# An attention and feed-forward block on eight cores: first tiles loaded in quarters and normalised in halves, a new order of the first twelve slots, and products of zeros on TensorE while it waits

## The chip, the cores and the metric

The kernel runs on the 8 cores of one Trainium2 chip. Each core has its own engines: TensorE (PE in the profile; its weight loads are PEld), VectorE (DVE), ScalarE (ACT), GpSimd (POOL) and SyncE (SP), and 16 DMA engines. They run their own instruction streams in order and wait for each other by semaphores. The cores don't talk to each other: each has half of the rows of one of four sequences. The metric is the device time in microseconds of the slowest core.

## The reference

```python
# x: (4, 2048, 2048) f32; 16 heads of 128; one key head and one value head for all
xn = layernorm(x)
q = (xn @ Wq).reshape(4, 2048, 16, 128); k = xn @ Wk; v = xn @ Wv
scores = einsum('bihd,bjd->bhij', q, k) / sqrt(128)        # causal
attn = softmax(where(j <= i, scores, -inf))
a = einsum('bhij,bjd->bihd', attn, v).reshape(4, 2048, 2048) @ Wo + bo
f = (silu(xn @ w_gate.T) * (xn @ w_up.T)) @ w_down.T       # hidden size 8192
return x + a + f
```

## The kernel before

A core has 1024 rows of its own ("own": 8 tiles of 128 rows, t = 0 to 7) and needs keys and values of the other 1024 rows of the sequence too ("oth": tiles 8 to 15). A tile of x (128 x 2048, f32, 1 MB) is loaded into `y_sb`, where the output is summed up later. It becomes `xnT`, normalised and transposed in bf16, in these steps:

- VectorE, `moments(t)`: four `bn_stats` of 512 columns (L714), `bn_aggr` (L717), plus epsilon (L719).
- GpSimd, `rstd(t)`: power -0.5 (L379). VectorE, `shift(t)`: the mean times that (L723).
- ScalarE, `normalise(t)`: one activation over 2048 columns into bf16 (L605), semaphore `a_xn`.
- TensorE, `transposes(t)`: two halves of 8 products with the identity (L434), into two PSUM buffers. There are two pairs of those, for even and odd tiles.
- The copies into `xnT`, both called `xnt_out(t)`: VectorE the first half (L727), ScalarE the second (L610).

The matrix products are cut into **slots**. A slot is 16 products of 512 columns (L504, `group(j)`) that contract the 2048 input channels of one chunk of weights (2048 x 128) with four tiles; it fills one of the four PSUM banks of `ring`. `part(j, lo, hi)` (L489) does a slot for tiles lo to hi - 1 only, so that it can begin ahead of the other tiles. The first 16 slots are gate, up, gate, up ... for four chunks each: slots 0 to 7 take chunks 0 to 7 with tiles 0 to 3, slots 8 to 15 the same chunks with tiles 4 to 7. A gate slot is followed by a tanh on ScalarE (L636) and a multiply on VectorE (L739), an up slot by a multiply on VectorE into `hact` (L743); both are called `after_group(j)`. They free the slot's bank. Behind slots 13 and 15 stand the keys and values of the own rows (L465, L472), then the first down projection, `back("down", 0)` (L554), and the regular rest: 16 rounds of gate and up slots with a down projection each, the attention worked in between the slots.

The chunks (1 MB in f32, 512 KB as bf16 in SBUF) are loaded by GpSimd's queue in the order of its program: the first two wait for tile 1's landing, others stand behind `rstd(1)`, `rstd(2)` and `rstd(3)`, and chunks 4 to 7 go out together. The tiles are loaded by SyncE's queue: 0 to 3 at once, 4 and 5 when chunk 3 has landed, 6 and 7 when chunk 5 has. The first weights for keys and values (`wkv_sb`) go out behind `rstd(5)`, the first down weights behind `rstd(7)`.

Every engine's program is written out by hand in this order; nothing reorders it. TensorE's opening is

```python
transposes(0); transposes(1); transposes(2)
part(0, 0, 2); transposes(3); part(0, 2, 4)
for j in range(1, 6): group(j)
transposes(4); group(6); transposes(5); group(7)
part(8, 4, 6); part(9, 4, 6)
transposes(6); transposes(7)
part(8, 6, 8); part(9, 6, 8)
group(10); group(11)
```

## Time and profile before

| | |
|---|---|
| median of three runs | 1764.97 us (1764.06 to 2065.5) |
| profiled execution | 1763.81 us |
| its spans, cores 0 to 7 | 1760.7, 1761.9, 1762.1, 1759.1, 1760.2, 1761.6, 1760.7, 1761.8 us |
| mean granted TensorE clock | 0.998 or 0.999 on every core |
| TensorE busy (core 2) | 1724.3 us, 98% of the span |
| VectorE, ScalarE, GpSimd busy | 58%, 21%, 7% |
| moved by DMA | 184.23 MB, 105 GB/s |

The span runs from a core's first instruction to its last; the profiled execution's time is 1.7 us above the longest span, that of core 2. All rows below are core 2's unless they name another. Busy time of TensorE says little of its pace: a product of 512 columns takes 216 ns from start to start at 2.4 GHz and twice that at 1.2 GHz. The granted clock of a stretch stands in the column PEclk (1.00 is 2.4 GHz, 0.50 is 1.2 GHz); in the first 29 us it stands at 1.00 while the products run at half pace, so there the pace has to be read from the products' own lengths.

### The profile page before, as it was taken

To read this page: it belongs to the slowest core of one execution; us is meant where nothing else is said; L and a number is where in the kernel's file an instruction comes from. 1 tells how busy PE (TensorE), PEld (TensorE's weight loads), DVE (VectorE), ACT (ScalarE), POOL (GpSimd) and SP (SyncE) were. 2 spreads that over 40 slices of the span, in tenths; PEclk is the share of its full clock that TensorE was granted. 3 is DMA by queue.
4 is the path that set the end of the run, shared out by engine and by line. 5 is a ranking of instruction groups with operands and counts; after the bars stand their busy time and mean duration, and the time that the engine had idled before them with its cause. 6 is when DMAs were issued, how large, how long until landed. Compare 5 with 4: busy or idle time off the path is not lost.

```text
span 1761.9 us, 25812 instructions; the slowest of 8 cores (1759.1 to 1762.1 us)
## 1 busy us (share of the span) xinstructions
PE 1724.3 (98%) x8784; PEld 833.9 (47%) x8784; DVE 1027.3 (58%) x1864; ACT 370.1 (21%) x726; POOL 128.5 (7%) x246
## 2 busy tenths in 40 slices
PE   5799999999999999999999999999999999999998
PEld 3455544444444444444444444444444444444443
DVE  3446444666556677467667575577666735555625
ACT  3313303222232211331221314311213110000000
POOL 1110100000000000001000000000000000000100
PEclk9999999999999999999999999999999999999999
DMA  9857455756576576478356574775565655533514
GB/s 208 200 87 154 97 95 74 123 92 103 98 111 112 87 115 106 68 117 136 71 85 116 84 124 80 113 115 97 82 98 99 105 107 96 96 59 61 96 26 191
DMA packets 190445, 184.23 MB, mean 105 GB/s; under 512 B 157808, under 2 KB 157936, under 8 KB 187120
## 3 DMA queue, kind: packets, MB, share of 16 engines
q0 software_dynamic: 32400, 118.50, 42.0%
q1 hardware_dynamic: 157632, 63.99, 17.4%
q8 instruction: 75, 1.23, 0.3%
q14 instruction: 50, 0.41, 0.1%
q10 hardware_dynamic: 288, 0.10, 0.0%
HBM read 254.90 MB, written 8.39 MB: 149 GB/s over the span
## 4 chain that ended last, share of the span: by engine, by line
PE 95%; DMA 3%; DVE 1%; ACT 0%; issue 0%; POOL 0%; SPq 0%; DVEq 0%; ACTq 0%; POOLq 0%
PE ring L504 54%; PE ring L554 31%; PE score L519 4%; PE avps L532 4%; DMA y_sb<-x_own 2%; DMA gu_ring<-wu_l 1%; DVE ln_st L714 1%; PE ring L489 0%; PE score L452 0%; PE score L456 0%; PE score L472 0%; PE score L465 0%; DVE stats L758 0%; ACT probs L655 0%; PE avps L434 0%
## 5 line engine op out<-in xcount | busy, mean ns | idle before, releaser
L504 PE MATMUL ring<-xnT,gu_ring 128*128 128x512 bf16 x4560 | 1020.0, 379 | 0.0
L504 PEld LDWEIGHTS ring<-xnT,gu_ring 128*128 128x128 bf16 x4560 | 444.9, 98 | 516.9 <-issue 1.4
L791 DVE TENSOR_TENSOR y_sb<-y_sb,ring 128x512 f32<-128x512 f32 x640 | 436.1, 687 | 107.6 <-PE ring L554 106.0
L554 PE MATMUL ring<-wd_sb,hact 128*128 128x512 bf16 x2048 | 444.8, 379 | 0.6 <-DVE y_sb L791 0.6
L554 PEld LDWEIGHTS ring<-wd_sb,hact 128*128 128x128 bf16 x2048 | 200.1, 98 | 242.6 <-issue 1.6
L655 ACT ACTIVATE probs<-score,stats 128x1024 bf16<-128x1024 f32 (+2 forms) x192 | 172.0, 896 | 588.6 <-DVE stats L755 588.6
L755 DVE TENSOR_REDUCE stats<-score 128x1 f32<-128x1024 f32 (+3 forms) x128 | 131.1, 1024 | 128.0 <-PE score L519 121.3
L752 DVE TENSOR_TENSOR score<-score,mask_sb 128x256 f32<-128x256 f32 x128 | 55.3, 432 | 197.7 <-PE score L519 197.7
L636 ACT ACTIVATE gated<-ring 128x512 f32<-128x512 f32 x128 | 76.3, 596 | 423.5 <-PE ring L504 418.8
L739 DVE SCALAR_TENSOR_TENSOR gated<-gated,ring 128x512 f32<-128x512 f32 x128 | 87.4, 683 | 124.0 <-ACT gated L636 124.0
L743 DVE SCALAR_TENSOR_TENSOR hact<-gated,ring 128x512 bf16<-128x512 f32 x128 | 87.6, 684 | 96.8 <-PE ring L504 96.2
L554 PE MATMUL ring<-wd_sb,qaT 128*128 128x512 bf16 x512 | 111.2, 379 | 0.0
L519 PE MATMUL score<-kT,qaT 128*128 128x512 bf16 (+1 forms) x320 | 93.5, 357 | 1.9 <-ACT probs L655 1.9
L366 POOL DMA_DIRECT2D gu_ring<-wg_l x64 | 34.3, 536 | 657.2 <-PE ring L504 584.2
L554 PEld LDWEIGHTS ring<-wd_sb,qaT 128*128 128x128 bf16 x512 | 50.1, 98 | 60.4
L532 PE MATMUL avps<-probsT,v_sb 128*128 128x256 bf16 x576 | 73.3, 273 | 0.1
L532 PEld LDWEIGHTS avps<-probsT,v_sb 128*128 128x128 bf16 x576 | 56.1, 98 | 16.6 <-issue 2.7
L758 DVE TENSOR_REDUCE stats<-score 128x1 f32<-128x256 f32 (+3 forms) x64 | 52.8, 825 | 6.6
L374 POOL DMA_DIRECT2D wd_sb<-wd_l x64 | 33.8, 529 | 293.0 <-PE ring L554 293.0
L519 PEld LDWEIGHTS score<-kT,qaT 128*128 128x128 bf16 x320 | 30.0, 98 | 43.3 <-issue 10.7
L366 POOL DMA_DIRECT2D gu_ring<-wu_l x64 | 33.9, 529 | 220.9 <-PE ring L504 176.9
L654 ACT ACTIVATE stats<-stats 128x1 f32<-128x1 f32 x64 | 18.9, 296 | 134.2 <-DVE stats L760 134.2
(64 smaller groups left out, 499.1 us busy)
## 6 DMA issues: line engine op xcount, KB each, us to landing
gu_ring<-wg_l POOLq DMA_DIRECT2D x64, 512.0 KB, 6.5
gu_ring<-wu_l POOLq DMA_DIRECT2D x64, 512.0 KB, 7.6
wd_sb<-wd_l POOLq DMA_DIRECT2D x64, 512.0 KB, 7.3
y_sb<-x_own SPq DMA_DIRECT2D x8, 1024.0 KB, 14.9
probsT<-x_oth SPq DMA_DIRECT2D x8, 1024.0 KB, 6.3
gu_ring<-wq_l POOLq DMA_DIRECT2D x16, 512.0 KB, 5.8
wd_sb<-wo_l POOLq DMA_DIRECT2D x16, 512.0 KB, 7.1
y<-y_sb SPq DMA_DIRECT2D x7, 1024.0 KB, 3.9
```

The source lines that it names most:

```text
L366: E.dma_start(out=gu_ring[:, n % N_CHUNK * 2048:(n % N_CHUNK + 1) * 2048], in_=chunk_src[n]).then_inc(d_gu[n % N_CHUNK], 16)
L504: mm = E.matmul(out, w[:, dc * 128:(dc + 1) * 128], xnT[:, dc * 1024 + th * 512: dc * 1024 + (th + 1) * 512], start=(dc == 0), stop=(dc == ...
L519: mm = E.matmul(score2[:, lo:hi], qa(sub.head, sub.tk), kT[:, sub.key0 + lo: sub.key0 + hi], start=True, stop=True)
L532: mm = E.matmul(avps[:, 0:256], v_sb[:, jt * 128:(jt + 1) * 128], pair_T(pair)[:, jt, :, :], start=(jt == 0), stop=(jt == n - 1))
L554: mm = E.matmul(out, lhs, wd_sb[:, es * 2048 + i * 512: es * 2048 + (i + 1) * 512], start=(i == 0), stop=(i == 3))
L636: E.activation(gated[:, (n - 1) % 2 * 512:((n - 1) % 2 + 1) * 512], ring[k % N_RING], AF.Tanh, scale=0.5).then_inc(a_tanh, 1)
L655: E.activation(prob(sub), score2[:, 0:sub.cols], AF.Exp, bias=negm(sub), accum_out=zsum(sub)).then_inc(a_exp, 1)
L739: E.scalar_tensor_tensor(buf, buf, 1.0, ring[k % N_RING], ALU.add, ALU.mult).then_inc(v_ring, 1)
L743: E.scalar_tensor_tensor(hact[:, hq * 1024 + th * 512: hq * 1024 + (th + 1) * 512], buf, 0.5, ring[k % N_RING], ALU.mult, ALU.mult).then_i ...
L752: E.tensor_add(diagonal, diagonal, mask_sb[:, :]).then_inc(v_mask, 1)
L755: E.reduce_max(negm(sub), score2[:, 0:sub.cols], axis=AX.X, negate=True).then_inc(v_max, 1)
L791: E.tensor_add(ysl, ysl, ring[k % N_RING]).then_inc(v_ring, 1)
```

## The change

- **Quarters.** Tiles 0 to 3 are loaded in four DMAs of 512 columns each, with a semaphore each (`d_first`), and VectorE takes the statistics of a quarter when it has landed. The first quarter's statistics of the next tile stand ahead of the shift of the tile before.
- **Halves.** ScalarE normalises every tile in two activations of 1024 columns, and TensorE waits for each half alone (`a_xn` counts halves now).
- **Products of zeros.** VectorE clears 512 columns of `hact` first of all. TensorE multiplies these zeros into bank 3 of the ring, which nothing else uses yet: 44 products of 512 columns ahead of tile 0, 10 ahead of tile 1 and 10 ahead of tile 2.
- **Order.** Slot 1 is split in parts like slot 0. Slots 2 to 7 then run with tile 4's transposes between 6 and 7; slots 8 to 11 are done tile by tile, in 16 products of 128 columns each, with the next tile's transposes between slots 10 and 11. VectorE and ScalarE follow that order.
- **Loads.** Tile 4 still waits for chunk 3; tiles 5, 6 and 7 wait for chunk 6. The weights for keys and values go out behind `rstd(6)`.

```diff
         def sync_program(E):
-            for t in range(NT):
-                if t >= 4:
-                    E.wait_ge(d_gu[3 + (t - 4) // 2 * 2], 16)
+
+            for t in range(4):
+                for i in range(4):
+                    E.dma_start(out=x_tile(t)[:, i * 512:(i + 1) * 512],
+                                in_=x_own_d[t * 128:(t + 1) * 128, i * 512:(i + 1) * 512]).then_inc(d_first[t][i], 16)
+
+            for t in range(4, NT):
+                E.wait_ge(d_gu[3 if t == 4 else 6], 16)
                 E.dma_start(out=x_tile(t), in_=x_own_d[t * 128:(t + 1) * 128, :]).then_inc(d_own[t], 16)
...
+            def idle_products(n):
+
+                for _ in range(n):
+                    E.matmul(ring[3], hact[:, 0:128], hact[:, 0:512], start=True, stop=True)
+
+            E.wait_ge(v_zero, 1)
+            idle_products(44)
             transposes(0)
+            idle_products(10)
             transposes(1)
+            idle_products(10)
             transposes(2)
             part(0, 0, 2)
             transposes(3)
+            part(1, 0, 2)
             part(0, 2, 4)
-            for j in range(1, 6):
+            part(1, 2, 4)
+            for j in range(2, 7):
                 group(j)
             transposes(4)
-            group(6)
-            transposes(5)
             group(7)
-            part(8, 4, 6)
-            part(9, 4, 6)
-            transposes(6)
-            transposes(7)
-            part(8, 6, 8)
-            part(9, 6, 8)
-            group(10)
-            group(11)
+            for t in range(4, NT):
+                for j in range(8, 11):
+                    part(j, t, t + 1)
+                if t + 1 < NT:
+                    transposes(t + 1)
+                part(11, t, t + 1)
...
-                E.activation(xn_nat(t), x_tile(t), AF.Identity,
-                             bias=ln(t, 29), scale=ln(t, 28)).then_inc(a_xn, 1)
+                for half in range(2):
+                    E.activation(xn_nat(t)[:, half * 1024:(half + 1) * 1024],
+                                 x_tile(t)[:, half * 1024:(half + 1) * 1024], AF.Identity,
+                                 bias=ln(t, 29), scale=ln(t, 28)).then_inc(a_xn, 1)
...
+            E.memset(hact[:, 0:512], 0.0).then_inc(v_zero, 1)
+            for i in range(4):
+                quarter(0, i)
+            variance(0)
+            quarter(1, 0)
             shift(0)
```

TensorE's opening before, up to slot 0's second half (the products into `turn`, `avps` and `score` are transposes, those into `ring` with `gu_ring` slots):

```order
L434 MATMUL turn<-id_sb,probs 128x128 x8
L434 MATMUL avps<-id_sb,probs 128x128 x8
L434 MATMUL score<-id_sb,probs 128x128 x16
L434 MATMUL turn<-id_sb,kT 128x128 x8
L434 MATMUL avps<-id_sb,kT 128x128 x8
L489 MATMUL ring<-xnT,gu_ring 128x256 x16
L434 MATMUL score<-id_sb,v_sb 128x128 x16
L489 MATMUL ring<-xnT,gu_ring 128x256 x16
```


and now, the row of 48 being slot 1's first half and the second halves of slots 0 and 1:

```order
L578 MATMUL ring<-hact 128x512 x44
L441 MATMUL turn<-id_sb,probs 128x128 x8
L441 MATMUL avps<-id_sb,probs 128x128 x8
L578 MATMUL ring<-hact 128x512 x10
L441 MATMUL score<-id_sb,probs 128x128 x16
L578 MATMUL ring<-hact 128x512 x10
L441 MATMUL turn<-id_sb,kT 128x128 x8
L441 MATMUL avps<-id_sb,kT 128x128 x8
L496 MATMUL ring<-xnT,gu_ring 128x256 x16
L441 MATMUL score<-id_sb,v_sb 128x128 x16
L496 MATMUL ring<-xnT,gu_ring 128x256 x48
```


Three blocks of products of zeros are new, and slot 1 starts ahead of tiles 2 and 3.

TensorE's stretch with tiles 4 to 7, before (the first row holds slots 1 to 5, the last one slots 10 and 11 with 12 and 13):

```order
L504 MATMUL ring<-xnT,gu_ring 128x512 x80
L434 MATMUL turn<-id_sb,probs 128x128 x8
L434 MATMUL avps<-id_sb,probs 128x128 x8
L504 MATMUL ring<-xnT,gu_ring 128x512 x16
L434 MATMUL score<-id_sb,probs 128x128 x16
L504 MATMUL ring<-xnT,gu_ring 128x512 x16
L489 MATMUL ring<-xnT,gu_ring 128x256 x32
L434 MATMUL turn<-id_sb,kT 128x128 x8
L434 MATMUL avps<-id_sb,kT 128x128 x8
L434 MATMUL score<-id_sb,v_sb 128x128 x16
L489 MATMUL ring<-xnT,gu_ring 128x256 x32
L504 MATMUL ring<-xnT,gu_ring 128x512 x64
```


and now (the first row is slots 2 to 6, the last one slot 11 with tile 6 and slots 8 to 11 with tile 7):

```order
L511 MATMUL ring<-xnT,gu_ring 128x512 x80
L441 MATMUL turn<-id_sb,probs 128x128 x8
L441 MATMUL avps<-id_sb,probs 128x128 x8
L511 MATMUL ring<-xnT,gu_ring 128x512 x16
L496 MATMUL ring<-xnT,gu_ring 128x128 x48
L441 MATMUL score<-id_sb,probs 128x128 x16
L496 MATMUL ring<-xnT,gu_ring 128x128 x64
L441 MATMUL turn<-id_sb,kT 128x128 x8
L441 MATMUL avps<-id_sb,kT 128x128 x8
L496 MATMUL ring<-xnT,gu_ring 128x128 x64
L441 MATMUL score<-id_sb,v_sb 128x128 x16
L496 MATMUL ring<-xnT,gu_ring 128x128 x80
```


Slot 7 and a quarter each of slots 8, 9 and 10 now stand between tile 4's and tile 5's transposes, and slots 8 to 11 go tile by tile.

VectorE's order from tile 4's statistics on, before (`y_sb` statistics are those of tiles 4 and 5; the rows that write `gated` and `hact` are the multiplies of gate and up slots; `TENSOR_SCALAR` is once epsilon, once the shift):

```order
L714 BN_STATS ln_st<-y_sb 128x6 x4
L717 BN_AGGR ln_st<-ln_st 128x2
L719 TENSOR_SCALAR ln_st<-ln_st 128x1
L723 TENSOR_SCALAR ln_st<-ln_st 128x1
L743 SCALAR_TENSOR_TENSOR hact<-gated,ring 128x512
L714 BN_STATS ln_st<-y_sb 128x6 x4
L717 BN_AGGR ln_st<-ln_st 128x2
L719 TENSOR_SCALAR ln_st<-ln_st 128x1
L723 TENSOR_SCALAR ln_st<-ln_st 128x1
L739 SCALAR_TENSOR_TENSOR gated<-gated,ring 128x512
```


and now, from behind tile 4's `bn_stats` to slot 7's multiply, which stands ahead of tile 5's shift:

```order
L733 BN_AGGR ln_st<-ln_st 128x2
L735 TENSOR_SCALAR ln_st<-ln_st 128x1
L766 SCALAR_TENSOR_TENSOR hact<-gated,ring 128x512
L746 TENSOR_SCALAR ln_st<-ln_st 128x1
L762 SCALAR_TENSOR_TENSOR gated<-gated,ring 128x512
L766 SCALAR_TENSOR_TENSOR hact<-gated,ring 128x512
L762 SCALAR_TENSOR_TENSOR gated<-gated,ring 128x512
L750 COPY xnT<-turn 128x8x128
L740 BN_STATS ln_st<-y_sb 128x6 x4
L733 BN_AGGR ln_st<-ln_st 128x2
L735 TENSOR_SCALAR ln_st<-ln_st 128x1
L766 SCALAR_TENSOR_TENSOR hact<-gated,ring 128x512
```


The multiplies of slots 4, 5 and 6 and the copy of tile 4 (`xnT<-turn`) have moved ahead of tile 5's statistics, and slot 3's multiply ahead of tile 4's shift.

## Rows read from the trace of the kernel before

**Rows 1.** Page, chain that ended last: share of the span by engine

```profile
PE 95%; DMA 3%; DVE 1%; ACT 0%; issue 0%; POOL 0%; SPq 0%; DVEq 0%; ACTq 0%; POOLq 0%
```

**Rows 2.** Stretches, core 2: start:end, length, busy us per engine, PEclk, DMA, GB/s

```profile
112.09:1757.00 1644.91, 1641.12 (x8195) 783.23 (x8192) 983.47 (x1777) 335.44 (x696) 115.04 (x217) 1.00 0.58 99
```

**Rows 3.** Timeline, TensorE: start us, us, line, operation, xcount, idle before

```profile
15.80 1.01 PE L434 MATMUL turn<-id_sb,probs 128*128 128x128 bf16 x8 [15.80 <-ACT probs L605]
...
26.11 3.37 PE L489 MATMUL ring<-xnT,gu_ring 128*128 128x256 bf16 x16
...
33.36 17.43 PE L504 MATMUL ring<-xnT,gu_ring 128*128 128x512 bf16 x80
...
56.75 1.05 PE L434 MATMUL score<-id_sb,probs 128*128 128x128 bf16 x16 [1.61 <-ACT probs L605]
...
65.45 5.32 PE L489 MATMUL ring<-xnT,gu_ring 128*128 128x256 bf16 x32 [4.19 <-DVE xnT L727]
...
73.82 3.65 PE L489 MATMUL ring<-xnT,gu_ring 128*128 128x256 bf16 x32 [1.27 <-ACT xnT L610]
77.31 13.98 PE L504 MATMUL ring<-xnT,gu_ring 128*128 128x512 bf16 x64
```

**Rows 4.** Chain of waits, pieces in order of time: start us, us, what

```profile
1.07 8.06 DMA y_sb<-x_own
...
21.42 10.67 DMA gu_ring<-wu_l
...
32.59 17.29 DMA y_sb<-x_own
...
94.74 3.57 PE score L472 x64
...
139.88 0.45 PE turn L434 x8
```

**Rows 5.** DMA issues, windows 13.0:13.5, 25.6:25.9, 26.2:26.4, 26.7:26.9, 32.0:32.5; us to landing

```profile
gu_ring<-wg_l POOLq DMA_DIRECT2D x1, 512.0 KB, 9.3
...
gu_ring<-wg_l POOLq DMA_DIRECT2D x1, 512.0 KB, 9.4
...
gu_ring<-wu_l POOLq DMA_DIRECT2D x1, 512.0 KB, 13.5
...
gu_ring<-wg_l POOLq DMA_DIRECT2D x1, 512.0 KB, 19.7
...
y_sb<-x_own SPq DMA_DIRECT2D x1, 1024.0 KB, 11.5
```

**Rows 6.** Timeline, VectorE and ScalarE (columns as rows 3)

```profile
9.23 2.47 DVE L714 BATCH_NORM_STATS2 ln_st<-y_sb 128x6 f32<-128x512 f32 x4 [9.23 <-DMA y_sb<-x_own]
...
43.81 2.47 DVE L714 BATCH_NORM_STATS2 ln_st<-y_sb 128x6 f32<-128x512 f32 x4 [1.89 <-DMA y_sb<-x_own]
...
47.90 0.69 DVE L743 SCALAR_TENSOR_TENSOR hact<-gated,ring 128x512 bf16<-128x512 f32 x1
48.09 2.09 ACT L605 ACTIVATE probs<-y_sb,ln_st 128x2048 bf16<-128x2048 f32 x1 [6.97 <-DVE ln_st L723]
...
56.24 0.99 ACT L610 COPY xnT<-avps 128x1024 bf16<-128x1024 bf16 x1
```

**Rows 7.** DMA issues, the stores in 1745:1762: count, KB each, us to landing

```profile
y<-y_sb SPq DMA_DIRECT2D x3, 1024.0 KB, 3.9
y<-y_sb SPq DMA_DIRECT2D x4, 256.0 KB, 3.7
```

**Rows 8.** Tile y_sb, its loads' issues: ns min/median/max, first to last start

```profile
L329 SPq DMA_DIRECT2D y_sb<-x_own x8: 328/420/1288, 1.1 to 40.2; - x8
```

**Rows 9.** Timeline, TensorE of core 3

```profile
55.83 1.05 PE L434 MATMUL score<-id_sb,probs 128*128 128x128 bf16 x16 [2.13 <-ACT probs L605]
56.72 5.30 PE L504 MATMUL ring<-xnT,gu_ring 128*128 128x512 bf16 x16
```

**Rows 10.** Stretch of core 3, columns as rows 2

```profile
58.00:60.00 2.00, 2.00 (x6) 0.73 (x5) 2.00 (x4) 1.88 (x1) 0.00 (x0) 0.50 1.02 201
```

More of the change, by code:

```diff
@@ L297, in build_nc @@
         d_const, d_bo, d_wkv = sem("d_const"), sem("d_bo"), sem("d_wkv")
-        d_own = [sem(f"d_own{t}") for t in range(NT)]
+        d_own = {t: sem(f"d_own{t}") for t in range(4, NT)}
+        d_first = [[sem(f"d_first{t}_{i}") for i in range(4)] for t in range(4)]
         d_oth = [sem("d_oth0"), sem("d_oth1")]
@@ L383, in gpsimd_program @@
             rstd(0)
-            E.wait_ge(d_own[1], 16)
+            E.wait_ge(d_first[1][3], 16)
             load_chunk(0)
@@ L397, in gpsimd_program @@
             rstd(5)
+            rstd(6)
             E.dma_start(out=wkv_sb, in_=wkv_d).then_inc(d_wkv, 16)
-            rstd(6)
             rstd(7)
@@ L429, in transposes @@
                 for half in range(2):
+                    E.wait_ge(a_xn, 2 * t + half + 1)
                     if t >= 2:
@@ L677, in scalar_program @@
             after_group(4)
-            normalise(5)
+            after_group(6)
             xnt_out(4)
-            normalise(6)
-            after_group(6)
-            xnt_out(5)
-            normalise(7)
-            xnt_out(6)
-            xnt_out(7)
+            for t in range(5, NT):
+                normalise(t)
+                xnt_out(t)
             after_group(8)
@@ L803, in after_slot @@
                     bias(C.bias_at[j])
-            moments(0)
-            shift(0)
-            for t in range(3):
-                moments(t + 1)
-                xnt_out(t)
-                shift(t + 1)
+            E.memset(hact[:, 0:512], 0.0).then_inc(v_zero, 1)
[3 more added lines that the diff above has]
+            quarter(1, 0)
+            shift(0)
+            quarter(1, 1)
+            quarter(1, 2)
+            quarter(1, 3)
+            variance(1)
+            for t in range(2, 4):
+                quarter(t, 0)
+                shift(t - 1)
+                xnt_out(t - 2)
+                quarter(t, 1)
+                quarter(t, 2)
+                quarter(t, 3)
+                variance(t)
+            xnt_out(2)
+            shift(3)
             xnt_out(3)
@@ L814, in vector_program @@
             moments(4)
+            after_group(3)
             shift(4)
-            after_group(3)
+            for j in range(4, 7):
+                after_group(j)
+            xnt_out(4)
             moments(5)
+            after_group(7)
             shift(5)
-            after_group(4)
-            moments(6)
-            shift(6)
-            after_group(5)
-            xnt_out(4)
-            moments(7)
-            shift(7)
-            after_group(6)
-            xnt_out(5)
-            after_group(7)
-            xnt_out(6)
+            for t in range(6, NT):
+                moments(t)
+                xnt_out(t - 1)
+                shift(t)
             xnt_out(7)
```

19 lines of the change are left out of this document (13 added, 6 removed).

## The prediction

> **What bounds the kernel now.** I read the chain of waits first. TensorE makes 95% of it [rows 1], and from 112 us to the end it is busy for 1641.12 of 1644.91 us [rows 2]. Nothing of that stretch is edited, so the change can only move the moment at which TensorE reaches it. The gain is a shift of the whole remainder, and the place to measure it is the end of slot 11, the last slot in the part of the order that is rewritten. In the kernel before, slots 10 to 13 are one row of 64 products of 512 columns that starts at 77.31 and takes 13.98 us [rows 3], so a slot (16 products) is 3.46 us and slot 11 ends at 77.31 + 6.91 = 84.2.
>
> The work up to there is small. At full clock a tile's 16 transposes take 0.9 us (8 of them 0.45, [rows 4]), and the 12 slots take 12 x 3.46 = 41.5, together 48.7 us. So 84.2 - 48.7 = 35.5 us go elsewhere: that is all this edit can ever win, 2.0% of the run. The trace of TensorE [rows 3] shows where they are: nothing before 15.80; transposes and the first part at half pace (16 products of 256 columns take 3.37 us at 26.11; 32 of them 3.65 at 73.82); tile 3 late, so that slot 1 starts at 33.36; 1.61 us idle at 56.75; 4.19 us idle at 65.45 and then 5.32 us for what costs 3.65 at 73.82, because the clock had been halved; 1.27 us idle at 73.82.
>
> Beside it lies the DMA. Landing times are the issue time plus the time to landing [rows 4, 5]: tile 0 at 9.1, chunk 0 at 22.4 (issued 13.1), chunk 3 at 32.1, chunk 4 at 35.1, chunk 5 at 39.7, tile 4 at 43.7, chunk 6 at 46.4, tile 5 at 49.9. Slot j needs chunk j for j up to 7, so TensorE can't run ahead of this stream; a faster start is worth something only where the chunk is already there.
>
> **Part 1: quarters, halves, products of zeros (up to 32 us).** Tile 0's statistics take 2.47 us after it has landed whole, at 9.1, and its normalisation 2.09 in one piece (of such lengths are [rows 6]). With quarters three of four statistics can be done while the last quarter flies, about 1.9 us, and with halves the first 8 transposes start 1.05 us sooner. First transposes: 15.8 - 1.9 - 1.05, near 12.9. The 44 products of zeros start near 1.5 us. At half clock a product of 512 columns costs 2 x 0.216 = 0.43 us, at full clock 0.216. At 65.45 the row shows 1.67 us lost, so 3.3 us at half pace and the clock back within the 5.3 us of that block. I take 4 to 7 us here: 9 to 16 products run slow and the block ends between 12.8 and 14.5; it delays tile 0 by 1.6 us at most. The two blocks of 10 cost 2.2 us each at full clock. My timetable for TensorE: tile 0 to 14.7, zeros to 16.9, tile 1 to 17.6 or so, zeros to 19.8, tile 2 to 21.3. All of this is ahead of chunk 0 at 22.4. What hides the products of zeros is that wait; their price if they stay at half clock is the third rival.
> From there by chunks: slot 0's first half 22.5 to 24.2 (half of the 3.65 us at 73.82); tile 3 transposed by 25.2; slot 1's first half waits for chunk 1 (about 25.3) and ends at 27.1; the two second halves end at 28.9 and 30.6. Before, slot 1 ended at 33.36 + 3.46 = 36.8. That is 6.2 us ahead, but it isn't kept: slots 2 to 5 end at 34.1, 37.5, 41.0 and 44.4, and then chunk 6 is not there.
>
> What the quarters do to the stream itself no row of a load shows. The nearest are the stores at the end: 256 KB land 3.7 us after issue, 1024 KB 3.9 us [rows 7]. So most of a transfer's time doesn't go with its size. Whether that part overlaps decides: in the kernel before it did, for tile 0 took 8.06 us alone, and yet chunk 0, queued behind four such tiles, had landed by 22.4 [rows 4, 5]. Bounds: no cost, or each paid in sequence, 16 x 3.7 = 59 us for tiles 0 to 3 instead of some 20. I take 0, near the overlapping case, with 1.5 us as the far end of the likely range: sixteen issues at a median of 0.42 us [rows 8] are out at 7.8 us and keep ahead of the data.
> The Trainium skill's page "DMA: Bandwidth & Descriptors", section "Bandwidth", asks for 1 MiB or more in a DMA for 75% of peak, and this edit cuts sixteen of a quarter of that. Its formula of about 2.0 us plus size over 436 GB/s would give 2.6 us for each, 42 us if they stood in a row; that result is a rival below. The rows bear it out for a lone transfer, not for queued ones.
>
> **Part 2: the middle, tiles 4 to 7 (32 to 84 us).** SyncE now issues tile 4 when chunk 3 lands and tiles 5 to 7 when chunk 6 does; before, 4 and 5 together, then 6 and 7. So chunk 6 no longer shares with tile 5 after 43.7: I put it at 45.1 (bounds 43.7 and 46.4). Tile 4 had only chunks beside it already, it stays at 43.7. At the 3.3 us that a chunk took (22.4 to 32.1 for three) and with the engines always busy, chunk 7 and tile 5 are there by 52 together, tile 6 by 55, tile 7 by 58; VectorE comes to them at 53.8, 57.9 and 62.
> TensorE: slot 6 from 45.1 to 48.5. VectorE: statistics of tile 4 from 43.8, its shift at about 47.9; the pow on GpSimd between them hides slot 3's multiply (0.69 us), which has moved ahead of the shift. ScalarE normalises tile 4 from 48.1 in two halves, to 49.2 and 50.2 [rows 6]. Transposes of tile 4 end at 50.7, slot 7 at 54.15, the tile-4 quarters of slots 8 to 10 at 56.85 (64 products of 128 columns take 3.57 us, [rows 4], so 0.9 us for 16).
> Here is the wait that takes the old ones' place. VectorE is in order: the multiplies of slots 4, 5, 6 and the copy of tile 4 stand ahead of tile 5's statistics now, and slot 4's waits for a tanh that stands behind tile 4's normalisation on ScalarE (50.2 + 0.6). So 50.9 + 4 x 0.72 = 53.8; statistics and pow as at 43.81 to 48.09, 4.3 us, normalisation from 58.0, first half 59.1. TensorE has been idle from 56.85: 2.25 us, then 0.5 more for the second half. Behind that the cycle is regular: transposes 0.9, one quarter 0.9, a short wait of 0.3 for ScalarE's copy (0.99, [rows 6]) and three quarters 2.7, which is 4.8 for a tile; ScalarE's own loop (copy 1.0, normalise 2.1, transposes, gaps) needs 3.9, VectorE's 4.0. Tile 5's transposes end at 60.6, tile 6's at 65.4, tile 7's at 70.2, and slot 11 at 70.2 + 0.9 + 0.25 + 3.6 = 75.0.
>
> **Behind it.** The load of the k and v weights moves behind one more pow on GpSimd, to about 61.7. With the landing times of tile 4 and tile 5, 11.5 and 17.3 us [rows 4, 5], as bounds they are there between 73 and 79; they are needed at the end of slot 13, 75.0 + 6.9 = 81.9. The four loads of the first down weights come behind them, at some 3.3 us each (chunks 0 to 3, 22.4 to 32.1) by 90, needed at 75.0 + 4 x 3.46 + 2 x 7.0 = 103, where 7.0 is a key-value block (16 products of 512 columns and the 3.57 us of [rows 4]). The rest is one transfer of the other half of x, which VectorE asks for at 83; if it is late, the key-value block on TensorE covers 7 us of it.
>
> **Sum.** 84.2 - 75.0 = 9.2 us. The profiled execution took 1763.81 us with a span of 1762.1, and the median shown is 1764.97, 1.2 above it. 1763.81 - 9.2 = 1754.6, against the median 1755.8. I say 1756.
>
> **Rivals.**
> 1. *The new 2.25 us wait halves the clock again.* On core 3 an idle time of 2.13 us was followed by a granted clock of 0.50 (1.2 GHz) and a slot of 5.30 us instead of some 3.6 [rows 9, 10], 1.7 us lost. On core 2 the 1.61 us at 56.75 did not do it. In the new order such a fall comes in the stretch without slack. With a chunk 6 at 46.4 (1.3 later) and the quarters' 1.5 us it leaves 9.2 - 1.7 - 1.3 - 1.5 = 4.7: 1758 to 1761. Chance 0.2.
> 2. *VectorE's queue is not late.* If tile 4 lands 2 to 3 us sooner, since no tile 5 stands behind it, its chain is ready when slot 6 ends and tile 5's too; only 0.9 and 3.6 us pieces are left after slot 7, and slot 11 ends at 71 to 72. That gives 12 to 13 us: 1751 to 1754. Against it: tile 4 was first in its queue already. Chance 0.17.
> 3. *The zeros don't raise the clock, or far later than real data did.* Slower than before. 44 x 0.43 = 18.8 us keep TensorE to 20.4, each block of 10 costs 4.3, each tile 1.8: tile 2 is done at 34.6 instead of 21.3. Slots 0 and 1 then end near 46, slots 2 to 7 at 69 with tile 4 in between, and 17.5 us of tiles 5 to 7 and the quarters give 87: 1768, 3 us slower. It decides once more than about 30 of the 44 run at half pace, for then slot 0 passes chunk 0 by more than the slack before chunk 6. Against it: products of real data did raise it, with gaps between them: half pace at 26.11, full pace from 33.36 on [rows 3]. Chance 0.04.
> 4. *Quarters slow the stream as lone transfers*, by the fixed part in [rows 7]: with a third of 59 us unhidden all chunks come 10 to 20 us later, 1765 to 1785. Chance 0.03. The formula of the Trainium skill's page "DMA: Bandwidth & Descriptors" above is this case.
> 5. *No change that can be seen* (within 3 us of 1765, a new wait in the middle eats it). Chance 0.06.
>
> **How the numbers follow.** The forecast, 1754 to 1758, has 0.5. Range for 8 in 10: from 1751.5 (most of rival 2) to 1761 (rival 1). About 2%, 35 us, is what a measurement of this kernel can tell from no change; the whole idle time is 35.5 us and chunk 0 alone keeps 20 of it, so faster by over 2% has 0.005. Slower by over 2% needs a bad form of rival 4: 0.01. The rest, 0.985, is within.
>
> **What would show it.** Right: products of zeros at 0.43 and then 0.216 us, ending by 14.5; slot 0 at 22.4; TensorE waiting before slot 6 for its chunk and before tile 5's transposes for ScalarE; slot 11 ending near 75; a table after 100 us like the old one. Wrong: chunk 0 later than 24, the first slot at half pace, a wait of over 3 us in 45 to 75, or down weights that end a wait at 103.

## The result, and the profile after

The changed kernel takes 1760.32 us in the median of 13 runs, against 1764.66 us for the kernel before in 13 runs on the same chip. The ratio is 0.9976, 95% interval [0.9967, 0.9985]: faster by 0.24%, 4.3 us. That is within 2%, and inside the predicted range, but half of the predicted 9 us. The ratios here leave out the executions in which the cores of a die were slowed as a whole, and so do the medians in the table of experiments; formed that way, the changed kernel's median is 1759.96 us against 1764.61, 4.6 us less.

The profiled execution took 1762.12 us, with spans between 1754.1 and 1760.6 us (before, 1759.1 to 1762.1). The slowest is core 6. It is not a typical one: it is the slowest of the ten executions that count, and in the other nine the cores lie 2.8 to 3.7 us apart, not 6.5, and in eight of them another core is the slowest. What follows on core 6 explains this execution and shows how a core can come late; the medians don't rest on it. The page's chain still has TensorE at 95%, as in [rows 1], so the gain has to be looked for at the end of slot 11 again. TensorE's timeline on core 2, the core of [rows 3]; columns as there, L578 are the products of zeros, L441 transposes, L496 parts of slots, L511 whole slots (a few records are missing from a trace, so 78 stands for 80 and 31 for 32):

```profile
1.87 11.54 PE L578 MATMUL ring<-hact 128*128 128x512 bf16 x44 [1.87 <-DVE hact L828]
13.82 0.61 PE L441 MATMUL turn<-id_sb,probs 128*128 128x128 bf16 x8 [0.41 <-ACT probs L620]
...
22.07 0.61 PE L441 MATMUL turn<-id_sb,kT 128*128 128x128 bf16 x8 [0.91 <-ACT kT L620]
23.20 0.61 PE L441 MATMUL avps<-id_sb,kT 128*128 128x128 bf16 x8 [0.52 <-ACT kT L620]
24.54 1.91 PE L496 MATMUL ring<-xnT,gu_ring 128*128 128x256 bf16 x16 [0.73 <-DVE xnT L750]
...
27.74 5.41 PE L496 MATMUL ring<-xnT,gu_ring 128*128 128x256 bf16 x48
32.98 17.43 PE L511 MATMUL ring<-xnT,gu_ring 128*128 128x512 bf16 x80
50.34 0.61 PE L441 MATMUL turn<-id_sb,probs 128*128 128x128 bf16 x8
...
60.14 0.87 PE L441 MATMUL score<-id_sb,probs 128*128 128x128 bf16 x8 [1.93 <-ACT probs L620]
...
62.08 4.54 PE L496 MATMUL ring<-xnT,gu_ring 128*128 128x128 bf16 x64
...
77.61 7.07 PE L511 MATMUL ring<-xnT,gu_ring 128*128 128x512 bf16 x32
```

The reader sees the zeros end at 13.4 and everything up to 32.98 at full pace (8 transposes in 0.61, a 256-column part in 1.91, not 3.37), slots 2 to 6 without a gap, the forecast wait of 1.93 us ahead of tile 5's transposes, and slot 11 ended at 77.61, where slot 12 begins. Before it was 84.2. So core 2 wins 6.6 us. Core 6, which sets the time, wins little:

```profile
22.67 0.61 PE L441 MATMUL turn<-id_sb,kT 128*128 128x128 bf16 x8 [1.12 <-ACT kT L620]
...
26.43 2.87 PE L496 MATMUL ring<-xnT,gu_ring 128*128 128x256 bf16 x16 [2.03 <-DMA gu_ring<-wg_l]
32.11 2.14 PE L441 MATMUL score<-id_sb,v_sb 128*128 128x128 bf16 x16 [2.81 <-ACT v_sb L620]
34.05 7.07 PE L496 MATMUL ring<-xnT,gu_ring 128*128 128x256 bf16 x48
41.17 17.21 PE L511 MATMUL ring<-xnT,gu_ring 128*128 128x512 bf16 x78
...
83.22 6.85 PE L511 MATMUL ring<-xnT,gu_ring 128*128 128x512 bf16 x31
```

Chunk 0 is late there (2.03 us idle for it), tile 3 later still (2.81), its 16 transposes take 2.14 us instead of 1.05, and slot 2 starts 8.2 us after core 2's. On core 6 again, the chain of waits (start, us, what), VectorE's timeline, and the row of the stretch 28 to 34 (columns as [rows 2]):

```profile
10.21 17.86 DMA y_sb<-x_own
28.17 0.70 DVE ln_st L727
```

```profile
21.92 0.69 DVE L727 BATCH_NORM_STATS2 ln_st<-y_sb 128x6 f32<-128x512 f32 x1 [0.24 <-DMA y_sb<-x_own]
24.43 0.69 DVE L727 BATCH_NORM_STATS2 ln_st<-y_sb 128x6 f32<-128x512 f32 x1 [1.82 <-DMA y_sb<-x_own]
28.17 0.69 DVE L727 BATCH_NORM_STATS2 ln_st<-y_sb 128x6 f32<-128x512 f32 x1 [3.04 <-DMA y_sb<-x_own]
```

```profile
28.00:34.00 6.00, 3.07 (x23) 2.17 (x21) 2.66 (x6) 3.27 (x3) 2.68 (x5) 0.50 0.99 152
```

Tile 3's last quarter was issued at 10.2 and landed at 28.1; VectorE waits for its quarters one by one, and TensorE, idle for most of that time, gets 1.2 GHz (0.50) when the data is there. The late tile and the halved clock add up.

Behind slot 11 a core's span has 1676.2 to 1678.1 us left in the kernel before and 1676.4 to 1678.0 in the changed one, so the place to look is the right one. Slot 11's end on all eight cores gives the balance ("slot 2" is the start of the first row of whole slots behind slots 0 and 1; for the kernel before, slot 1's start in [rows 3] plus 3.46, and slot 11's row start plus 6.91):

| | slot 2 starts, mean (largest) | slot 11 ends, mean (largest) | between, mean |
|---|---|---|---|
| before | 35.9 (36.9) | 83.9 (85.5) | 48.0 |
| forecast (core 2) | 30.6 | 75.0 | 44.4 |
| changed | 35.7 (41.2) | 79.6 (83.2) | 43.9 |

The middle does what was forecast. What stands ahead of slot 2 does not: on the mean it wins 0.2 us, not 6.2.

### The profile page after: what moved, and what is told of

Read it like the earlier page. It is cut to its first block, busy times and chain, and to the rows that moved or that the text cites. A ratio compares the mean times of both kernels' runs of the same rounds, so it can differ in the third digit from the quotient of the medians.

```text
span 1760.6 us, 26213 instructions; the slowest of 8 cores (1754.1 to 1760.6 us)
## 1 busy us (share of the span) xinstructions
PE 1731.2 (98%) x8859; PEld 845.6 (48%) x9024; DVE 1027.9 (58%) x1865; ACT 374.0 (21%) x742; POOL 128.4 (7%) x246
## 4 chain that ended last, share of the span: by engine, by line
PE 95%; DVE 1%; DMA 1%; issue 1%; ACT 1%; SPq 0%; DVEq 0%; POOL 0%; ACTq 0%; POOLq 0%
PE ring L511 54%; PE ring L561 31%; PE score L526 4%; PE avps L539 4%; DMA y_sb<-x_own 1%; PE ring L496 1%; SPq L331 0%; PE score L463 0%; PE score L459 0%; PE score L479 0%; PE score L472 0%; DVE stats L781 0%; ACT probs L671 0%; PE avps L441 0%; PE turn L441 0%
## 5 line engine op out<-in xcount | busy, mean ns | idle before, releaser
L511 PE MATMUL ring<-xnT,gu_ring 128*128 128x512 bf16 x4415 | 999.7, 379 | 5.0
L511 PEld LDWEIGHTS ring<-xnT,gu_ring 128*128 128x128 bf16 x4512 | 440.1, 98 | 511.6 <-issue 1.4
L778 DVE TENSOR_REDUCE stats<-score 128x1 f32<-128x1024 f32 (+3 forms) x128 | 131.1, 1024 | 130.1 <-PE score L526 122.7
L381 POOL DMA_DIRECT2D wd_sb<-wd_l x64 | 33.8, 529 | 293.0 <-PE ring L561 293.0
L373 POOL DMA_DIRECT2D gu_ring<-wu_l x64 | 33.9, 529 | 220.9 <-PE ring L511 176.9
```

The lines of the kernel that those rows point to most:

```text
L373: E.dma_start(out=gu_ring[:, n % N_CHUNK * 2048:(n % N_CHUNK + 1) * 2048], in_=chunk_src[n]).then_inc(d_gu[n % N_CHUNK], 16)
L511: mm = E.matmul(out, w[:, dc * 128:(dc + 1) * 128], xnT[:, dc * 1024 + th * 512: dc * 1024 + (th + 1) * 512], start=(dc == 0), stop=(dc == ...
L778: E.reduce_max(negm(sub), score2[:, 0:sub.cols], axis=AX.X, negate=True).then_inc(v_max, 1)
```

## The experiments

Each kernel ran beside the kernel before on the same chip, with 4 to 9 executions that count. The difference is that of the two medians; the last two columns are means over the eight cores of the one profiled execution.

| label | median us | minus before | ratio [95%] | slot 2 | slot 11 ends |
|---|---|---|---|---|---|
| e1_whole | 1757.39 | -7.2 | 0.9956 [0.9942, 0.9971] | 33.3 | 77.4 |
| e2_nozeros | 1759.69 | -4.9 | 0.9973 [0.9962, 0.9985] | 36.1 | 79.7 |
| e3_fill | 1760.11 | -4.5 | 0.9973 [0.9962, 0.9984] | 36.1 | 79.3 |
| e4_hold | 1762.39 | -2.2 | 0.9988 [0.9978, 0.9998] | 37.4 | 81.1 |
| e5_whole_nozeros | 1756.67 | -7.6 | 0.9957 [0.9944, 0.9970] | 33.9 | 76.5 |
| e6_whole_queue | 1756.53 | -7.8 | 0.9958 [0.9942, 0.9974] | 33.4 | 75.6 |
| e7_order_alone | 1756.79 | -7.5 | 0.9958 [0.9945, 0.9971] | 34.8 | 77.3 |
| e8_quarters_alone | 1767.95 | +3.7 | 1.0019 [1.0008, 1.0029] | 37.2 | 86.7 |
| e9_rows | 1759.88 | -3.7 | 0.9981 [0.9971, 0.9990] | 37.6 | 79.7 |
| e10_order_queue | 1756.73 | -6.8 | 0.9963 [0.9950, 0.9976] | 34.2 | 77.1 |
| e11_half_loads | 1756.78 | -6.8 | 0.9963 [0.9950, 0.9976] | 33.8 | 77.0 |
| e12_rows_spread | 1757.34 | -7.0 | 0.9960 [0.9948, 0.9972] | 33.5 | 76.9 |
| e13_two_small | 1759.36 | -5.0 | 0.9975 [0.9964, 0.9985] | 35.0 | 78.8 |

**Whole loads.** Only the loads of tiles 0 to 3 go back to one DMA each.

```diff
-                for i in range(4):
-                    E.dma_start(out=x_tile(t)[:, i * 512:(i + 1) * 512], ...).then_inc(d_first[t][i], 16)
+                E.dma_start(out=x_tile(t), in_=x_own_d[t * 128:(t + 1) * 128, :]).then_inc(d_first[t][3], 16)
```

> The changed kernel with tiles 0 to 3 loaded whole again (four DMAs of 1024 KB; the four statistics of a tile all wait for it), everything else as changed. Theory Q, that the quarters make the x stream late and let it lose against the chunks' queue: tile 3 is there by 19 to 21 us and chunk 0 by 21.5 to 23.5 on every core as in the kernel before, no core's clock falls near 25 us, slot 11 ends by 78.5 on the latest core, and the time is 1757 (3 less than the changed kernel's 1760.3). Rival S, that the stream is late for another reason (the products of zeros, the cores' common start) and quarters are free: tile 3 is late as in the changed kernel, 24 to 28 us on some cores, first statistics are later by 2 us, and the time is 1760 to 1762.

The time falls to 1757.4, and the cores start nearly together: slot 2 starts at 32.8 to 34.4 on every core, where the changed kernel has 32.6 to 41.2. TensorE on core 2:

```profile
21.91 0.61 PE L439 MATMUL turn<-id_sb,kT 128*128 128x128 bf16 x8 [0.26 <-ACT kT L618]
...
27.09 0.61 PE L439 MATMUL score<-id_sb,v_sb 128*128 128x128 bf16 x8 [0.52 <-ACT v_sb L618]
27.53 5.40 PE L494 MATMUL ring<-xnT,gu_ring 128*128 128x256 bf16 x48
32.77 17.43 PE L509 MATMUL ring<-xnT,gu_ring 128*128 128x512 bf16 x80
...
59.58 0.61 PE L439 MATMUL score<-id_sb,probs 128*128 128x128 bf16 x8 [1.93 <-ACT probs L618]
...
77.52 7.07 PE L509 MATMUL ring<-xnT,gu_ring 128*128 128x512 bf16 x32
```

Even without quarters tile 2's transposes start at 21.91 and tile 3's end at 27.5, where the forecast had 21.3 and 25.2 for their ends.

**No zeros.** The three calls of `idle_products` and TensorE's wait for the cleared columns are left out; the rest stays, VectorE's memset too.

> The changed kernel without the 64 products of zeros, everything else as changed. If the full clock they give is worth something: transposes of tiles 0 to 2 and slot 0's first half run at half pace, slot 0's first half ends 1.7 us later and the clock rises only in the parts of slots 0 and 1; 1 to 3 us more than the changed kernel, 1761.5 to 1763. If the wait for chunk 0 and tile 3 swallows it: 1760.3, no change. If the zeros do harm (power or memory traffic that delays the loads): tile 3 and chunk 0 land 1 to 2 us earlier than in the changed kernel and the time is 1758 or less.

No difference to the changed kernel. With whole loads too:

> The new order and the normalisation in halves, tiles 0 to 3 loaded whole, no products of zeros (against e1_whole this takes only the zeros away, and e1_whole took the quarters away from the changed kernel). With the loads on time slot 0 starts near 22.5 us. If the full clock matters there: slot 0's first half and tile 3's transposes run at half pace (1.7 and 0.9 us more), the clock rises in slots 0 and 1, and slot 2 starts 2 to 3 us later than in e1_whole; part of it is hidden before slot 6: 1 to 2.5 us more than e1_whole, about 1758.5. Rival: the clock falls again later anyway or the time is hidden before chunk 6, and there is no difference from e1_whole (within 0.7 us).

The record of the granted clock shows no fall between 40 and 86 us on any core here, and the time can't be told from that of the whole loads with zeros (1756.5 to 1756.9 us against 1756.1 to 1759.4).

**Filling the new wait** with nine products on data that is there, so that TensorE isn't idle ahead of tile 5:

```diff
+            def filler(n):
+                for _ in range(n):
+                    E.matmul(avps[:, 0:512], xnT[:, 0:128], xnT[:, 0:512], start=True, stop=True)
+
...
+                if t == 4:
+                    filler(9)
                 if t + 1 < NT:
                     transposes(t + 1)
```

> The changed kernel with nine more products of 512 columns (of xnT with itself, into the PSUM bank that tile 4's copy has left) where TensorE waits for tile 5's normalisation. They fill 1.94 of the 1.93 us. Theory G, that this wait's cost is partly the clock it lets fall: no granted clock of 0.50 between 58 and 68 us on any core, 1.7 us back on the cores that had it (0, 1, 2, 5 and 7 of 8), none on cores 3 and 6, which were the latest, so the slowest core gains 0 to 1: 1759.3 to 1760.3. Rival: the clock falls by something else, and nothing changes or 0.2 us are lost.

Core 0 of this kernel, then core 2 of the changed kernel in the stretch behind the wait:

```profile
60.20 1.89 PE L577 MATMUL avps<-xnT 128*128 128x512 bf16 x8
62.09 0.61 PE L441 MATMUL score<-id_sb,probs 128*128 128x128 bf16 x8
```

```profile
60.20:63.60 3.40, 3.13 (x31) 2.90 (x32) 3.03 (x8) 2.04 (x3) 1.08 (x2) 0.52 0.26 22
```

The fall to 1.2 GHz behind the wait, seen on cores 0, 1, 2, 5 and 7 of the changed kernel, is gone on all cores. Yet the time is the same. A reading that fits both profiles, not shown by itself: the slowest cores of the changed kernel, 6 and 3, had only 0.78 us of that wait, since their start was so late that tile 5 was nearly ready, so the fill saves what the slowest core doesn't have to save. Their loss lies at tile 3, and on the slowest core of this kernel (3) TensorE waited 3.24 us for tile 3 and the clock fell there too.

**Chunk loads held back** until tile 2's last quarter is there, so that the tiles have the DMA engines alone.

```diff
-            E.wait_ge(d_first[1][3], 16)
+            E.wait_ge(d_first[2][3], 16)
```

> The changed kernel, but GpSimd's first chunk load waits for tile 2's last quarter instead of tile 1's, so that fewer of tile 3's quarters share the DMA engines with the chunks' queue. Theory R, that quarters lose the share between two queues because a packet of 2 KB gets the turn that a whole row of 8 KB got before: tile 3 is there by 20 to 22 us on all cores, the wait of up to 2.8 us for it and the clock's fall near 25 us go, chunk 0 lands within 1 us of where it did, and the time is 1758 (2 less). Rival: the x stream is slow by itself, then tile 3 is 1 us earlier at most, chunk 0 2 us later, and the time is 1760 to 1763.

Tile 3 lands between 19.6 and 21.7 on all cores (changed: 21.3 to 28.1, whole loads: 18.6 to 20.8), so it was mostly the chunks that held it back. Yet the kernel is 2 us slower. The wait stands on GpSimd, and `rstd(1)` is queued behind the first two chunk issues there. VectorE on core 0:

```profile
21.41 0.21 DVE L746 TENSOR_SCALAR ln_st<-ln_st 128x1 f32<-128x1 f32 x1 [4.75 <-POOL ln_st L386]
```

So tile 1's shift waits 4.75 us for a power that could have been taken at once, and chunk 0 lands as late as 27.3. The run shows what held tile 3 back, but its time has a cause of its own, so it does not say what the lateness of tile 3 costs.

**The order alone** and **the quarters alone.** The first has the new order and the new waits of the loads, but whole loads, whole normalisations and no zeros. The second is the kernel before with only the loads and statistics in quarters.

> Only the new order and the new waits of the loads: tiles 0 to 3 loaded whole, every tile normalised in one activation of 2048 columns, no products of zeros. If the order carries the gain: some 5 us under the kernel before, 1759 to 1760, as tiles 5, 6 and 7 are each 1 us later than with halves (2.09 in one piece against a first half after 1.19). Rival: halves are worth nothing, as their two activations take 2.37 us instead of 2.09, and the time is e5's. Rival: the order alone brings nothing and halves or zeros carry it: 1763 or more.

> The kernel before, with tiles 0 to 3 loaded in quarters and their statistics taken quarter by quarter, nothing else changed. Theory Q: quarters make tile 0 about 1 us and tile 3 two to eight us later by losing turns to the chunks' queue, so that slot 1 and its followers start later: slower than the kernel before by 1 to 3 us, 1766 to 1768. Rival: the statistics that are hidden (1.9 us) pay for it and the time is the same, 1764 to 1765; or they win: 1763.

They answer the main question: 7.5 us faster, and 3.7 us slower. The changed kernel's 4.6 is close to their sum, 3.8. "The order" here holds the new order of the slots and the new waits of the loads together; no run parts the two. TensorE on core 0 of the order alone, L494 parts, L509 whole slots:

```profile
25.71 3.23 PE L494 MATMUL ring<-xnT,gu_ring 128*128 128x256 bf16 x16
28.78 1.06 PE L439 MATMUL score<-id_sb,v_sb 128*128 128x128 bf16 x16
29.67 5.40 PE L494 MATMUL ring<-xnT,gu_ring 128*128 128x256 bf16 x48
35.13 17.21 PE L509 MATMUL ring<-xnT,gu_ring 128*128 128x512 bf16 x78
...
61.00 1.05 PE L439 MATMUL score<-id_sb,probs 128*128 128x128 bf16 x16 [1.63 <-ACT probs L613]
...
71.77 0.83 PE L494 MATMUL ring<-xnT,gu_ring 128*128 128x128 bf16 x12 [1.31 <-issue]
...
78.52 6.85 PE L509 MATMUL ring<-xnT,gu_ring 128*128 128x512 bf16 x31
```

It starts 2.4 us later than the whole loads with zeros (35.13 against 32.77: the first part at half pace, no halves), and waits less for tile 5 (1.63) and shows no fall of the clock behind that. Slot 11 ends at 77.3 on the mean against 77.4. So the lead of halves and zeros, 1.5 us on the mean at slot 2, is spent by slot 11. The row with "issue" is a wait for nothing that the profile shows. Cores 0, 2 and 4 have one of 1.2 to 1.3 us, and they have this kernel's three latest ends of slot 11 (78.4 to 78.6) and its longest spans. That wait, and not a late load, is what they have and the other cores haven't.

**VectorE's queue rearranged**, once with whole loads, halves and zeros, once on the order alone: the tanh of slot 4 goes ahead of tile 4's normalisation, the multiplies of slots 3 and 4 ahead of tile 4's statistics, tile 5's statistics ahead of slot 6's multiply, and tile 5 is loaded when chunk 5 has landed.

```diff
-                E.wait_ge(d_gu[3 if t == 4 else 6], 16)
+                E.wait_ge(d_gu[3 if t == 4 else 5 if t == 5 else 6], 16)
```

> e1_whole, with slot 4's tanh ahead of tile 4's normalisation on ScalarE, the multiplies of slots 3 and 4 ahead of tile 4's statistics on VectorE, tile 5's statistics ahead of slot 6's multiply, and tile 5's load released by chunk 5 instead of chunk 6. Theory G: the wait of 1.93 us for tile 5's normalisation (and the clock that falls behind it) is the queue's, as worked out in the prediction; it shrinks below 1 us, no clock falls near 61 us, and the time is 2 to 3 us under e1_whole, about 1754.5. Rival: another wait takes its place (tile 5's load itself, or tile 6's), and less than 1 us is won.

> The kernel with the new order alone, and in addition VectorE's and ScalarE's queues rearranged as in the run on the queue: the tanh of slot 4 ahead of tile 4's normalisation, the multiplies of slots 3 and 4 ahead of tile 4's statistics, tile 5's statistics ahead of slot 6's multiply, tile 5 loaded after chunk 5. Theory: the wait of 1.6 us for tile 5 goes but chunk 7 comes later and takes it back: 1756 to 1758 us, 0.995 to 0.9965 of before, no better than the order alone. Rival: what hid the gain was the halves and the zeros, so it shows here: 1754.5 to 1755.5.

On core 2 of the first the wait for tile 5 is gone and slot 11 ends 3.1 us sooner than with whole loads alone; then a row of core 3:

```profile
58.22 1.09 PE L439 MATMUL score<-id_sb,probs 128*128 128x128 bf16 x16
...
74.41 7.07 PE L509 MATMUL ring<-xnT,gu_ring 128*128 128x512 bf16 x32
```

```profile
74.52 2.84 PE L494 MATMUL ring<-xnT,gu_ring 128*128 128x128 bf16 x48 [1.51 <-issue]
```

So the wait was VectorE's queue, as the forecast had it. But cores 3 and 6 stand 1.51 and 1.04 us for nothing that the profile shows, end slot 11 at 77.2 and 77.1 where the mean is 75.6, and the slowest core sets the time. In the second kernel the gain isn't there at all. Chunk 7 does land later (48.8 to 52.0 us, in the order alone 46.7 to 48.2), but no slot waits for it; the wait has moved. On core 0, as on every core, TensorE now stands 1.18 us ahead of tile 4, whose normalisation now stands behind the tanh of slot 4, and still 0.74 ahead of tile 5, together more than the 1.63 of the order alone:

```profile
51.92 0.61 PE L439 MATMUL turn<-id_sb,probs 128*128 128x128 bf16 x8 [1.18 <-ACT probs L613]
...
59.84 1.05 PE L439 MATMUL score<-id_sb,probs 128*128 128x128 bf16 x16 [0.74 <-ACT probs L613]
```

Neither kernel differs from the order alone by more than these intervals can show.

**Why quarters cost.** Four other cuts of tiles 0 to 3 separate the number of DMAs from the size of their pieces. A quarter of columns moves 128 pieces of 2 KB; a chunk's pieces are 4 KB, a whole tile's 8 KB. The ranges are over the eight cores of the profiled execution; the edits below the table are abridged.

| cut of a tile | DMAs | piece | minus before | tile 0 lands | chunk 0 issued | tile 3 lands | chunk 0 lands |
|---|---|---|---|---|---|---|---|
| whole (e1) | 1 | 8 KB | -7.2 | 7.2 to 9.1 | 12.0 to 13.4 | 18.6 to 20.8 | 21.5 to 23.0 |
| every fourth row (e12) | 4 | 8 KB | -7.0 | 8.6 to 9.0 | 12.6 to 13.2 | 19.4 to 20.5 | 21.7 to 22.4 |
| halves of columns (e11) | 2 | 4 KB | -6.8 | 7.7 to 9.9 | 11.6 to 13.6 | 19.8 to 23.5 | 21.3 to 23.7 |
| quarters 0, 2 and 1, 3 (e13) | 2 | 2 KB | -5.0 | 9.0 to 10.5 | 14.1 to 15.1 | 20.7 to 23.7 | 23.8 to 25.2 |
| quarters (changed) | 4 | 2 KB | -4.6 | 9.4 to 10.5 | 13.1 to 14.0 | 21.3 to 28.1 | 23.8 to 26.7 |
| 32 neighbouring rows (e9) | 4 | 8 KB | -3.7 | 9.3 to 10.0 | 14.5 to 15.3 | 23.8 to 24.9 | 24.8 to 25.8 |

```diff
+                    E.dma_start(out=x_tile(t)[i * 32:(i + 1) * 32, :], ...)      # e9
+                    E.dma_start(out=x_tile(t)[i::4, :], ...)                     # e12
+                    E.dma_start(out=x_tile(t).rearrange("p (a b f) -> p b a f", a=2, b=2)[:, i], ...)   # e13, i < 2
```

> The changed kernel with tiles 0 to 3 still loaded by four DMAs each, but cut by rows: 32 rows of 2048 columns (whole rows of 8 KB) instead of 128 rows of 512 columns (pieces of 2 KB). The statistics of a tile wait for all four. The number of DMAs and their 256 KB each stay the same. Theory 'small pieces': the quarters cost their 3.4 us because their pieces of 2 KB lose against the chunks' larger ones on the shared DMA engines; then this kernel does like the one with whole tiles, 1756 to 1758 us, 0.995 to 0.9965 of the kernel before, with tile 3 there by 21 us and chunk 0 by 23. Rival 'number of DMAs': sixteen DMAs instead of four cost it whatever their shape; then 1760 to 1762, 0.9972 to 0.998, with chunk 0 after 23.7 as in the changed kernel.

> The changed kernel with tiles 0 to 3 loaded in two DMAs of 1024 columns each (pieces of 4 KB) instead of four of 512. Theory 'small pieces': with pieces as large as the chunks' own the two queues are even, most of the cost is gone: 1756.5 to 1758.5 us, 0.9953 to 0.9967 of before, tile 3 there by 22. Rival 'number of DMAs': half as many extra DMAs, about a third of the cost left if it goes by extra DMAs (4 instead of 12): 1757.8 to 1759, so this run separates the two only together with the one cut by rows.

> The changed kernel with tiles 0 to 3 in four DMAs each, every fourth row in one (32 whole rows of 8 KB, spread over all 128 partitions); statistics wait for all four. The cut by 32 neighbouring rows took 1760.1 us, but there a tile came only every 4.7 us, with pieces of 8 KB at some 600 ns each instead of 309, so it spoke of that cut. Theory 'small pieces': here the pieces are large and spread, so the cost is gone: 1756 to 1757.8, 0.995 to 0.9967 of before, tile 3 by 21 us, chunk 0 by 23. Rival 'number of DMAs': 1759 to 1761, 0.997 to 0.998, as with quarters of columns. A third outcome, a tile every 4.7 us again, would say that a DMA of 32 rows is slow wherever they lie.

> The changed kernel with tiles 0 to 3 in two DMAs each, one for the column quarters 0 and 2, one for 1 and 3: pieces of 2 KB as in the changed kernel, but the number of DMAs of the run with halves, which took 1756.9 us. Theory 'small pieces': the cost comes back, 1759 to 1761, 0.997 to 0.998, chunk 0 after 23.7 on most cores or tile 3 after 22. Rival 'number of DMAs': 1756.5 to 1757.8, 0.995 to 0.9967, as with halves.

Four DMAs of whole rows spread over the tile cost nothing, two DMAs of 2 KB pieces bring most of the cost back; the runs of the two kernels don't overlap (1756.8 to 1758.0 and 1758.6 to 1761.2). So it is the size of the pieces, not the number of DMAs. The time follows chunk 0's landing in the table, not tile 3's: with halves tile 3 is late on four cores (22.4 to 23.5) and the time is none the worse, but its slot 2 starts at 31.5 on one core and at 36.8 on another. The first cut by rows missed both theories: 32 neighbouring rows are slow by themselves, before any chunk shares the engines. All packets from 12 to 16 us on core 2, first of the order alone, then of that cut, then of every fourth row:

```profile
DMA packets 187, 1.25 MB, mean 312 GB/s; under 512 B 28, under 2 KB 35, under 8 KB 35
```

```profile
DMA packets 166, 0.91 MB, mean 227 GB/s; under 512 B 55, under 2 KB 55, under 8 KB 55
```

```profile
DMA packets 228, 1.22 MB, mean 305 GB/s; under 512 B 79, under 2 KB 79, under 8 KB 79
```

The pieces cost in two ways. First, the tiles' own stream is slow before any chunk moves. From 2 to 7 us on core 6, before and changed (q1 are the tiles: packets, MB, share of the 16 engines' time):

```profile
q1 hardware_dynamic: 190, 1.43, 97.6%
q1 hardware_dynamic: 232, 0.44, 69.3%
```

On the eight cores it is 1.01 to 1.43 MB before and 0.44 to 0.88 in the changed kernel, so tile 0 lands 0.8 to 3.1 us later, and chunk 0, which waits for tile 1, goes out later. (Every fourth row has 0.74 to 0.92 there and catches up, so the stretch alone doesn't decide.) Second, what is left of the tiles meets the chunks. From 16 to 20 us on core 6, before, then changed, the chunks being q0:

```profile
q0 software_dynamic: 137, 0.52, 81.7%
q1 hardware_dynamic: 42, 0.25, 18.0%
```

```profile
q1 hardware_dynamic: 417, 0.76, 90.7%
q0 software_dynamic: 18, 0.07, 9.1%
```

Before, the tiles are nearly through by then and the chunks have the engines. With 2 KB pieces the tiles still have 0.76 MB to move, and chunk 0, issued at 14.0, has no packet on the engines ahead of 18.6. From then on the chunks take over. From 20 to 21, then from 23 to 24 us, changed kernel, core 6:

```profile
q0 software_dynamic: 25, 0.10, 64.8%
q1 hardware_dynamic: 72, 0.12, 41.9%
```

```profile
q0 software_dynamic: 44, 0.17, 87.1%
q1 hardware_dynamic: 14, 0.02, 7.5%
```

Tile 3's last quarters crawl beside the chunks: 0.12 MB in the first of these microseconds, 0.02 in the last, and the last quarter lands at 28.1; with the chunks held back they were nearly on time. Whether an engine takes turns between the two queues packet by packet is not shown: over the core the counts go from 72 against 25 to 14 against 44, and these rows don't tell which engines still had packets of both.

## Why the prediction was wrong, by its steps

**What bounds the kernel, and where to measure: right.** What a core needs behind slot 11 stayed within 1676.2 to 1678.1 us, and slot 11's end moved by 4.2 us on the mean of the cores for 4.3 us of time. (The profiled executions themselves differ by only 1.7 us, and their latest ends of slot 11 by 2.3.)

**Part 1, the step that failed: the quarters' cost, taken as 0 with 1.5 us as the far end.** It is 3.7 us on the kernel before and some 3 us in the new order (-7.2 whole, -4.6 quarters). The argument looked at what a transfer costs beside its bytes, found it hidden by overlap [rows 4, 5], and that was right: four DMAs of whole rows cost nothing. It left out the pieces. The stores of [rows 7] compare 256 KB with 1024 KB and say nothing of 2 KB against 8 KB pieces, above all not beside a second queue whose pieces are larger. The bounds, 0 and 59 us, held the cost, but the value taken and its near range came from the wrong kind of row. The issues weren't out at 7.8 us either: the sixteenth started at 10.2 on core 6; every fourth row has as many, as late, and lost nothing by it. The prediction had named its own sign: a chunk 0 later than 24 us. It came on six of the eight cores.

A second miss lies in the same part. Slots 0 and 1 were to be done at 30.6; with whole loads it is 33.3. Tile 2's transposes ended near 23.6, not 21.3, and tile 3's at 27.5, not 25.2: tiles come every 3.7 us or so through landing, statistics, GpSimd, shift, two halves (which take 2.4 us together against the 2.09 of the whole) and transposes, and I had put them closer. Chunk 0 was not the last wait.

**Halves and products of zeros: right in what they do, worth nothing.** The block of 44 ended at 13.1 to 14.4 (forecast 12.8 to 14.5), its products ran at full pace from 5 to 8 us on, and so did all first parts on core 2. The runs without them are as fast.

**Part 2, the middle: right in its waits, with some luck in its sum.** 43.9 us from slot 2 to slot 11's end against 44.4; the new wait at tile 5 1.68 to 1.94 + 0.27 to 0.62 us on six cores against 2.25 + 0.5, and 0.78 on the two late ones; 0.35 to 0.66 for the copies against 0.3. The 44.4 held 0.7 us for chunk 6 and nothing for the clock. Chunk 6 was waited for on one core only, 0.42 us on core 4, since slots 2 to 5 came later than forecast; it landed at 46.3 to 48.7, not 45.1. And the clock fell on five cores. The order alone gave 1756.8 us where 1756 was forecast, but not by the forecast sum: its slot 2 started at 34.8, 4.2 us later than forecast, and slot 11 ended at 77.3, not 75.0.

**Rival 1** was nearest: the clock fell behind the new wait on five cores, the quarters cost, and the gain was 4.3 us (its 4.7). That is luck in part, for its parts were otherwise sized: quarters 1.5 there and about 3 here, chunk 6 next to nothing, and filling the wait, which kept the clock up, won no time. **Rivals 2 to 4** fell: VectorE's queue was late, zeros raise the clock, and quarters are not paid as lone transfers. Rival 5, a change of under 3 us, is missed by little. By the Trainium skill's page "DMA: Bandwidth & Descriptors", section "Bandwidth", a DMA should move 1 MiB or more; here DMAs of 256 KB cost nothing where their pieces were whole rows spread over the partitions (e12), so the trace doesn't bear that out for queued transfers.

**What stays open.** Why the tiles' stream is slow with 2 KB pieces, alone and beside the chunks, how the engines share their time between the two queues, and how much of the cost is due to each. Why the cores differ so much in this profile (slot 2 at 32.6 on core 4, 41.2 on core 6): the split is there before any chunk moves, for cores 1, 3, 5 and 6 have 0.44 to 0.49 MB of tiles from 2 to 7 us and the four others 0.77 to 0.88, and these four start slot 2 first. What ends the waits marked "issue", which the slowest cores of the order alone have. No version was found that beats the order alone.

## What to carry to other kernels

Before a load is cut finer, look at the length of its contiguous pieces and at who else uses the DMA engines then: 2 KB pieces were late from the first tile on and later still beside the chunks' queue; 8 KB pieces spread over the tile were on time in one DMA or in four; 4 KB pieces cost no time, though some cores got tile 3 late. Where several edits come together, price each against the slowest core: here the new order with its new waits made the gain, two edits were idle, and the quarters gave half of it back. Filler products and an earlier start are worth nothing on cores that don't set the time, or where data sets the next wait.
